# A two-layer conditioned kernel: its prologue with mean and variance from products with ones, two load queues, rounded rank biases and folds by batch

### What does this kernel compute?

```python
def layer0(x, ada_emb, base_up, base_down, ln_gamma, ln_beta, W1, bias1, W2, bias2):
    mu = jnp.mean(ada_emb, axis=-1, keepdims=True)
    var = jnp.mean(jnp.square(ada_emb - mu), axis=-1, keepdims=True)
    c = (ada_emb - mu) / jnp.sqrt(var + LN_EPS) * ln_gamma + ln_beta
    h = jax.nn.gelu(c @ W1 + bias1, approximate=False)
    w = h @ W2 + bias2
    a1, b1, a2, b2 = [t.reshape(B, D, R) for t in jnp.split(w, 4, axis=-1)]
    u = jnp.einsum('btd,bdr->btr', x, a2)
    mid = jnp.einsum('btd,dl->btl', x, base_down) + jnp.einsum('btr,blr->btl', u, b2)
    mid = jax.nn.gelu(mid, approximate=False)
    v = jnp.einsum('blr,btl->btr', b1, mid)
    out = jnp.einsum('btl,kl->btk', mid, base_up) + jnp.einsum('bkr,btr->btk', a1, v)
    return x + out
...
    for e in range(E):
        h = jax.nn.gelu(context_c @ ew1[e] + eb1[e], approximate=True)
        y = h @ ew2[e] + eb2[e]
        out = out + w_be[:, e][:, None, None] * mask[e][None, :, None] * y
    shared = jax.nn.gelu(context_c @ sw1 + sb1, approximate=True) @ sw2 + sb2
    return out + shared
...
    x = x + layer0(x, cond, ...)
    x = x + layer1(x, cond, ...)
```

### Which lines change?

- cond's mean and its sum of squares come from products of a matrix of ones with cond and with its squared, centred values, on TensorE; the copy of cond on every partition (256 KB of the first transfer) goes, as do VectorE's statistics.
- W1 and the rank biases are loaded from ScalarE's queue, the rest from SyncE's.
- The rank biases are split into a rounded part and a rest, and are added by two products of rounded values behind the rank products instead of ahead of them by one fp32 product. Both stages have own places in PSUM.
- The products of ones are 7 + 2 + 4 ahead of the product with W1 (14 before) and 3 + 2 + 2 + 2 behind it (8 + 4 + 5 + 2 + 1 before).
- Stage 0's folds and effective weights come by batch: both halves of batch 0 first; the last fold comes after `mid_high(1)` and `mid_low(0)`.
- In layer 0 ScalarE computes each GELU twice, once into the rounded part; VectorE's rounding copy goes.
- VectorE's last two writes are in reverse order (342 columns, then 170), each with a store of its own.

```diff
 
 FOLDS = [(0, 0), (0, 1), (1, 0), (1, 1)]
 
+EFFS = [[(0, 0), (1, 0), (0, 1), (1, 1)], FOLDS]
+
...
@@ -53,8 +55,7 @@
 C_GBIAS = C_GATEW + THIRDS * KT * E
 C_EBIAS = C_GBIAS + 3 * E
 C_SBIAS = C_EBIAS + BIASES * E
-C_CROW = C_SBIAS + BIASES
-SMALLC = C_CROW + B * D
+SMALLC = C_SBIAS + BIASES
 
 CHUNK = RANK * KT * P
...
@@ -90,8 +91,7 @@
         base_w = sb("base_w", [P, KT, D])
         eff = sb("eff", [P, 2, KT, P])
 
-        stats = sb("stats", [P, B, 6])
-        moments = sb("moments", [P, B, 2])
+        squares = sb("squares", [P, KT, B])
         rstd = sb("rstd", [P, B])
         cnorm = sb("cnorm", [P, KT, B])
...
@@ -125,11 +125,16 @@
         idx_down = sb("idx_down", [P, E])
 
 
-        sb("pad", [P, 216])
+        sb("pad", [P, 232])
         x = sb("x", [P, BLOCKS, KT, N])
         x_hi = sb("x_hi", [P, BLOCKS, KT, N], f32r)
         x_lo = sb("x_lo", [P, BLOCKS, KT, N], f32r)
         landing = sb("landing", [P, PAIRS, PIECE])
+
+        third = ExitStack()
+        aux_hi = sb("aux_hi", [RANK, AUXC], f32r, stack=third)
+        aux_lo = sb("aux_lo", [RANK, AUXC], f32r, stack=third)
+        third.close()
         wa_hi = sb("wa_hi", [P, PAIRS, PIECE], f32r)
         wa_lo = sb("wa_lo", [P, PAIRS, PIECE], f32r)
...
@@ -159,7 +164,9 @@
         down_ps = pb("down_ps", [P, 2 * KT, N])
         HC_PS = up_ps[:, 0, 0:KT * B]
         MOD_PS = up_ps[:, 1, 0:B * 2 * E]
-        LRA_PS, LRB_PS = down_ps[:, 0, 0:D], down_ps[:, 1, 0:D]
+        LRA_PS = [down_ps[:, stage, 0:D] for stage in range(2)]
+        LRB_PS = [down_ps[:, stage, D:2 * D] for stage in range(2)]
+        MEAN_PS, VAR_PS = up_ps[:, 2, 0:B], up_ps[:, 2, B:2 * B]
         EFF_PS = [down_ps[:, 2 + b, :] for b in range(B)]
         SPIN_PS = up_ps[:, 3, 0:P]
...
@@ -231,8 +248,6 @@
         @block.sync
         def _(sp):
             sp.dma_start(par[:, :], small).then_inc(s_small, 16)
-            sp.dma_start(w1s[:, :, :], w1).then_inc(s_w1, 16)
-            sp.dma_start(auxs[:, :], aux).then_inc(s_aux, 16)
 
             def load_w2(stage, c):
...
@@ -273,9 +288,15 @@
             for n, (unit, blk) in enumerate(VISITS):
                 if unit and (unit - 1) % TOPK == TOPK - 1:
                     for k in range(KT):
-                        sp.wait_ge(s_evac, MID_TILES + n * KT + k + 1)
-                        sp.dma_start(out[:, blk, k, :], x[:, blk, k, :]).then_inc(s_out, 16)
-            sp.wait_ge(s_out, 16 * BLOCKS * KT)
+                        if n == len(VISITS) - 1 and k == KT - 1:
+                            for i, (_, lo, hi) in enumerate(reversed(PARTS[blk % HALVES])):
+                                sp.wait_ge(s_evac, MID_TILES + n * KT + KT + i)
+                                sp.dma_start(out[:, blk, k, lo:hi],
+                                             x[:, blk, k, lo:hi]).then_inc(s_out, 16)
+                        else:
+                            sp.wait_ge(s_evac, MID_TILES + n * KT + k + 1)
+                            sp.dma_start(out[:, blk, k, :], x[:, blk, k, :]).then_inc(s_out, 16)
+            sp.wait_ge(s_out, 16 * (BLOCKS * KT + 1))
 
         @block.gpsimd
...
@@ -297,10 +318,13 @@
         @block.scalar
         def _(act):
             a = nc.scalar
+            act.dma_start(w1s[:, :, :], w1).then_inc(s_w1, 16)
+            act.dma_start(auxs[:, :], aux).then_inc(s_aux, 16)
             a.preload_act_table(ACT.Sqrt)
             act.wait_ge(s_const, 1)
             act.wait_ge(s_var, 1)
-            a.activation(rstd[:, :], moments[:, :, 1], ACT.Sqrt, bias=eps[:, 0:1]).then_inc(s_std, 1)
+            a.activation(rstd[:, :], VAR_PS, ACT.Sqrt, bias=eps[:, 0:1],
+                         scale=1.0 / D).then_inc(s_std, 1)
             a.preload_act_table(ACT.Gelu)
             act.wait_ge(s_hc, 1)
...
@@ -315,27 +339,29 @@
             def rank_a(stage):
                 act.wait_ge(s_lra, stage + 1)
                 for b in range(B):
-                    last = a.activation(lr_a[:, b, :], LRA_PS, ACT.Identity,
+                    last = a.activation(lr_a[:, b, :], LRA_PS[stage], ACT.Identity,
                                         scale=par[:, C_ROWS + b:C_ROWS + b + 1])
                 last.then_inc(s_lra_sb, 1)
 
             def rank_b(stage, lh):
                 act.wait_ge(s_lrb, KT * stage + lh + 1)
                 n = slice(lh * P, (lh + 1) * P)
-                a.activation(lr_b[:, n], LRB_PS[:, n], ACT.Identity).then_inc(s_lrb_sb, 1)
+                a.activation(lr_b[:, n], LRB_PS[stage][:, n], ACT.Identity).then_inc(s_lrb_sb, 1)
 
             def x_half(blk):
                 act.wait_ge(s_x[blk], 16)
                 a.activation(x_hi[:, blk, :, :], x[:, blk, :, :], ACT.Identity).then_inc(s_xhi, 1)
 
-            def gelu_pair(pair, func, bias):
-                if pair >= 2:
-                    act.wait_ge(s_split, pair - 1)
+
+
+            def gelu_mid(blk):
+                if blk >= 2:
+                    act.wait_ge(s_split, blk - 1)
                 for j in range(2):
-                    act.wait_ge(s_up, 2 * pair + j + 1)
-                    a.activation(act_out[:, pair % 2, j, :], up_ps[:, 2 * (pair % 2) + j, :], func,
-                                 **bias(j)).then_inc(s_gelu, 1)
-
+                    act.wait_ge(s_up, 2 * blk + j + 1)
+                    src = up_ps[:, 2 * (blk % 2) + j, :]
+                    a.activation(mid_hi[:, blk, j, :], src, ACT.Gelu)
+                    a.activation(act_out[:, blk % 2, j, :], src, ACT.Gelu).then_inc(s_gelu, 1)
 
             def gelu_ring(g, bias):
                 pair = MID_PAIRS + g
@@ -349,22 +375,19 @@
                     a.activation(act_out[:, pair % 2, j, :], src, ACT.Gelu_apprx_tanh,
                                  **bias(j)).then_inc(s_gelu, 1)
 
-            def no_bias(j):
-                return {}
-
             rank_a(0)
             rank_b(0, 0)
             rank_b(0, 1)
             x_half(0)
             x_half(1)
-            gelu_pair(0, ACT.Gelu, no_bias)
+            gelu_mid(0)
             x_half(2)
-            gelu_pair(1, ACT.Gelu, no_bias)
+            gelu_mid(1)
             act.wait_ge(s_fold, B * KT)
             rank_a(1)
+            x_half(3)
+            gelu_mid(2)
             rank_b(1, 0)
-            x_half(3)
-            gelu_pair(2, ACT.Gelu, no_bias)
             rank_b(1, 1)
 
             def weight_hi(unit, q):
...
@@ -432,16 +455,12 @@
                 return a.unsqueeze(2).to_broadcast([P, KT, B])
 
             dve.wait_ge(s_small, 16)
-            for b in range(B):
-                at = C_CROW + b * D
-                last = v.bn_stats(stats[:, b, :], par[:, at:at + D])
-            step(last)
-            for b in range(B):
-                last = v.bn_aggr(moments[:, b, :], stats[:, b, :])
-            last.then_inc(s_var, 1)
             cond = par[:, C_COND:C_COND + KT * B].rearrange("p (k b) -> p k b", k=KT)
-            dve.wait_ge(s_var, 1)
-            step(v.tensor_tensor(cnorm[:, :, :], cond, over_k(moments[:, :, 0]), ALU.subtract))
+            dve.wait_ge(s_mean, 1)
+            step(v.scalar_tensor_tensor(cnorm[:, :, :], over_k(MEAN_PS), -1.0 / D, cond, ALU.mult,
+                                        ALU.add))
+            v.tensor_tensor(squares[:, :, :], cnorm[:, :, :], cnorm[:, :, :],
+                            ALU.mult).then_inc(s_square, 1)
             step(v.tensor_tensor(cnorm[:, :, :], cnorm[:, :, :],
                                  over_b(par[:, C_GAMMA:C_GAMMA + KT]), ALU.mult))
             dve.wait_ge(s_std, 1)
@@ -456,6 +475,12 @@
                     .rearrange("p r (k m n) -> p r k m n", k=KT, n=RANK)[:, :, :, 0:B, 0])
             v.tensor_copy(diag, hcond[:, :, :].unsqueeze(1)
                           .to_broadcast([P, RANK, KT, B])).then_inc(s_diag, 1)
+
+            dve.wait_ge(s_aux, 16)
+            v.tensor_copy(aux_hi[:, :], auxs[:, :]).then_inc(s_auxhi, 1)
+            dve.wait_ge(s_auxhi, 1)
+            v.tensor_tensor(aux_lo[:, P:], auxs[:, P:], aux_hi[:, P:].bitcast(fp32),
+                            ALU.subtract).then_inc(s_auxlo, 1)
 
             dve.wait_ge(s_silu, 1)
             timew = par[:, C_TIMEW:C_TIMEW + KT * 2 * E].rearrange("p (k n) -> p k n", k=KT)
@@ -472,9 +497,9 @@
 
             def effective(stage, lh, b):
                 dve.wait_ge(s_base[stage], 16)
-                dve.wait_ge(s_fold, stage * B * KT + FOLDS.index((lh, b)) + 1)
+                dve.wait_ge(s_fold, fold_at(stage, lh, b))
                 n = slice(lh * P, (lh + 1) * P)
-                at = stage * B * KT + FOLDS.index((lh, b)) + 1
+                at = eff_at(stage, lh, b)
                 if at > 1:
                     dve.wait_ge(s_eff, at - 1)
...
@@ -491,13 +516,6 @@
                 v.tensor_tensor(x_lo[:, blk, :, :], x[:, blk, :, :],
                                 x_hi[:, blk, :, :].bitcast(fp32), ALU.subtract).then_inc(s_xlo, 1)
 
-            def split_pair(pair, hi, lo):
```

(111 more changed lines are left out.)

### What did one profiled run look like?

How to read it: one execution, slowest core, us unless ns; L and a number is a source line. 1 busy time by engine, 2 the same in 40 slices (tenths; PEclk the granted TensorE clock), 3 DMA queues, 4 the chain that set the end, 5 groups by cost and what they waited for, 6 DMA issues and landing times.

```text
span 315.5 us, 3959 instructions
## 1 busy us (share of the span) xinstructions
PE 311.1 (99%) x1562; PEld 256.2 (81%) x1562; DVE 140.0 (44%) x220; ACT 167.3 (53%) x276; POOL 1.4 (0%) x22
## 2 busy tenths in 40 slices
PE   8999999999999999999999999999999999999995
PEld 8777878888888888888888888888888888888884
DVE  2058699846546423427132464234272332412332
ACT  3433588873565635475544756364765445353630
POOL 1000000000000000000000000000000000000000
PEclk9999999999999999999999999999999999999999
DMA  7999700003421400032200224010010000000101
GB/s 209 419 402 422 292 4 0 2 0 92 174 69 66 133 2 0 0 118 84 68 0 2 68 68 133 2 66 0 0 69 0 0 2 0 0 1 2 66 0 66
DMA packets 6370, 24.46 MB, mean 78 GB/s; under 512 B 712, under 2 KB 712, under 8 KB 5328
## 3 DMA queue, kind: packets, MB, share of 16 engines
q1 hardware_dynamic: 6352, 24.22, 21.0%
HBM read 22.12 MB, written 2.10 MB: 77 GB/s over the span
## 4 chain that ended last, share of the span: by engine, by line
PE 99%; DVEq 0%; DVE 0%; issue 0%; POOL 0%; POOLq 0%
PE down_ps L697 15%; PE down_ps L698 15%; PE down_ps L699 15%; PE up_ps L698 14%; PE up_ps L697 14%; PE up_ps L699 14%; PE up_ps L704 4%; PE down_ps L714 3%; PE up_ps L793 1%; PE up_ps L802 1%; PE down_ps L741 1%; PE up_ps L794 1%; PE down_ps L708 1%; PE up_ps L751 0%; PE up_ps L762 0%; DVEq L72 0%
## 5 line engine op out<-in xcount | busy, mean ns | idle before, releaser
L663 DVE TENSOR_TENSOR h_lo<-act_out,h_hi 128x1024 fp32r<-128x1024 f32 x48 | 58.8, 1225 | 146.3 <-ACT act_out L349 146.3
L348 ACT ACTIVATE h_hi<-up_ps,bias_sel 128x512 fp32r<-128x512 f32 x64 | 44.2, 690 | 81.7 <-PE up_ps L699 81.4
L697 PE MATMUL up_ps<-x_hi,wa_lo 128*128 128x512 f32 x128 | 49.9, 390 | 0.0
L699 PE MATMUL up_ps<-x_lo,wa_hi 128*128 128x512 f32 x128 | 49.8, 389 | 0.0
L698 PE MATMUL up_ps<-x_hi,wa_hi 128*128 128x512 f32 x128 | 49.8, 389 | 0.0
L699 PE MATMUL down_ps<-h_lo,wa_hi 128*128 128x512 f32 x128 | 49.8, 389 | 0.0
L697 PE MATMUL down_ps<-h_hi,wa_lo 128*128 128x512 f32 x128 | 49.8, 389 | 0.0
L698 PE MATMUL down_ps<-h_hi,wa_hi 128*128 128x512 f32 x128 | 49.8, 389 | 0.0
L349 ACT ACTIVATE act_out<-up_ps,bias_sel 128x512 f32<-128x512 f32 x64 | 43.6, 682 | 0.0
L348 ACT ACTIVATE h_hi<-up_ps,par 128x512 fp32r<-128x512 f32 x32 | 22.1, 692 | 30.3 <-PE up_ps L699 30.1
L697 PEld LDWEIGHTS up_ps<-x_hi,wa_lo 128*128 128x128 f32 x128 | 24.0, 188 | 5.0
(11 more groups left out here) (127 smaller groups left out, 340.4 us busy)
## 6 DMA issues: line engine op xcount, KB each, us to landing
landing<-experts SPq DMA_DIRECT2D x20, 512.0 KB, 4.1
w<-w SPq DMA_DIRECT2D x8, 1024.0 KB, 15.5
x<-xT SPq DMA_DIRECT2D x4, 512.0 KB, 16.1
yT<-x SPq DMA_DIRECT2D x8, 256.0 KB, 2.0
par<-small SPq DMA_DIRECT2D x1, 313.0 KB, 3.4
w1s<-w SPq DMA_DIRECT2D x1, 256.0 KB, 3.7
base_w<-base SPq DMA_DIRECT2D x1, 256.0 KB, 9.8
w1s<-base SPq DMA_DIRECT2D x1, 256.0 KB, 21.1
```

Of the source, the lines that this page charges most:

```text
L348: a.activation(h_hi[:, g % RING, j, :], src, ACT.Gelu_apprx_tanh, **bias(j))
L663: v.tensor_tensor(h_lo[:, g % RING, :, :], act_out[:, g % 2, :, :], h_hi[:, g % RING, :, :].bitcast(fp32), ALU.subtract).then_inc(s_split, 1)
L697: mm(dst, w_lo, v_hi, start=start, stop=False)
L699: return mm(dst, w_hi, v_lo, start=False, stop=stop)
```

### What were the times without the change?

| what | before |
|---|---|
| time, median of 3 runs | 317.28 us (316.65 to 317.8) |
| the profiled execution: its time / its span | 317.31 us / 315.5 us |
| PE busy (TensorE's matmuls) | 311.1 us, 99% |
| ACT busy (ScalarE) | 167.3 us, 53% |
| DVE busy (VectorE) | 140.0 us, 44% |
| the first transfer, `par` | 313.0 KB, 3.4 us from issue to landing |
| a chunk of W2 | 1,024.0 KB |

### What was predicted before the run?

TensorE was taken to set the time. Gross savings were 4.0 us; layer 0 starting 3.6 us earlier, less 1.5 us of waits, left 2.1 us net, plus perhaps 0.1 us from the last store: 315.2 us, range 313.8 to 316.5.

### Faster or slower?

New time over old: 1.0064, so slower.

| what | before | changed |
|---|---|---|
| median (lowest to highest), 21 runs each | 316.85 us (316.59 to 317.8) | 320.09 us (316.38 to 321.54) |
| runs of the changed kernel | | 6 at 316.38 to 316.67, 15 at 319.86 to 321.54 |
| the profiled execution's span | 315.5 us | 319.3 us |
| PE busy (TensorE) | 311.1 us, 99% | 314.2 us, 98% |
| ACT busy (ScalarE) | 167.3 us, 53% | 171.2 us, 54% |

The ratio is 1.0064, with a 95% interval of 1.0038 to 1.0090: slower, though by less than 2%. It is lower than the quotient of the two medians, 1.0102, because it averages both groups of the changed kernel's runs and leaves out the ones more than 1.5% above its fastest. The two groups of the changed kernel are the main thing to explain: nothing lies between 316.67 and 319.86 us, while all runs of the kernel before lie within 1.2 us. The profiled execution belongs to the upper group.

What follows compares the result with a forecast made beforehand.

Steps and rivals of the forecast that it cites:

- the new start: Kernel start: 14 fillers become 13 with four tiny products between them and two more TensorE-VectorE handoffs; claimed about even.
- strongest rival: First 10 us of rank products and folds: fewer fillers leave gaps, TensorE stays slow; 319.3 us, slower given 0.04.
- the loads of W2: Rank products: W2 chunks pace them, 2.6 us each; stage 0's fourth lands at about 15.2 us instead of 15.9.
- Eleven fillers less: Behind cond's product with W1: fillers go from 20 to 9, claimed to remove 2.7 us.
- layer 0 at about 18.5 us: Start of layer 0, after the fourth chunk's fold, VectorE's sum and rounding of x: claimed 3.6 us earlier.
- Rounding the rank biases: Rank biases: 2.3 us now, estimated 1.0 us as rounded single passes, so 1.3 us less.
- ScalarE's second GELU: Layer 0: about 4.4 us more ScalarE work delays other steps, so TensorE waits about 1.5 us.
- the forecast's 2.1 us: Start of the layer-0 down products: claimed net gain of 2.1 us, with the same packed work from there on.

### Why was the prediction wrong?

The forecast was 315.2 us, faster with a chance of 0.85. Measured were 320.09 us against 316.85 us.

**The main cause.** The change cuts the unbroken run of filler products at the kernel's start from 14 to 7 and puts products of only 2 columns (the sums for cond's mean and variance) among the rest, and behind that start TensorE reaches its fast rate at 15.7 us instead of 6.1 us in the two profiled executions (by the first clock record of each trace). A filler takes 0.48 us at the slow rate and 0.25 us at the fast one, and everything in the prologue, which TensorE fills without a gap, is stretched with it. That 15 of 21 runs were so late is read from their times, which fall into two groups 4.1 us apart (means 320.6 and 316.5 us). The widening of the four products shows the cause best: with 128 columns of the same values in each, and order, waits and fillers as they were, the kernel took 316.96 us, 316.71 to 317.38 us in all 10 runs, the rate rose at 6.9 us, and layer 0 started at 19.48 us instead of 23.11 us. With the statistics back on VectorE and 14 fillers in one piece it took 316.18 us (315.99 to 316.50 us, 6 runs); with seven more fillers ahead of the narrow products, 318.43 us. The kernel before with the new statistics alone got the late group too (3 of 12 runs at 323 us and one at 319.9 us, beside 8 at 318 us). In an execution of the faster group with the same start (its kernel has ten more fillers behind the product with W1) the rate rose at 4.6 us, and the fillers behind the mean's products took 0.27 us each; in the changed kernel's late one they took 0.53 us.

The Trainium skill, in "TensorE: Matmul & The Clock Gate", section "What's actually happening", says that "the default state is throttled, and activity releases the throttle"; the trace agrees, with 0.48 us a filler first and 0.25 us later. The same section also says that the point of release varies by ±500 ns from run to run. It does vary here, but by more: in four profiled executions, of four kernels that start with 14 fillers in one piece, the fillers took 4.72, 5.82, 6.00 and 6.34 us, and the rate rose at 3.8, 6.1, 6.5 and 7.2 us.

**The step that failed.** The forecast put the new start at nothing: "At the start 14 fillers become 13 with four tiny products between them, which is about even." It counted records and durations, and treated the products as equal; behind the products of 2 columns the fast rate came 9.6 us later in the profiled execution. The forecast named a late fast rate as its strongest rival, at 319.3 us, but gave it 0.04 and the wrong condition: it looked for gaps, from having fewer fillers. That its 319.3 us came near the late group is luck: it priced a slow filler at 0.416 us, the mean of 14 across the rise, where one takes 0.48 us, and a slow stretch over the rank products and folds, where the slow stretch ended within the rank products. There are no gaps in the slow stretch (TensorE is busy for 2.00 of 2.00 us from 7 to 9 us), and putting ten fillers back behind the product with W1 left both groups in place, 318.1 to 318.5 us and 321.7 to 322.1 us, 5 runs each.

With the rate in time the start was nearer to even. In the early execution the product with W1 started at 7.16 us, 0.35 us later than the 6.81 us before; with the widened products, where the rate rose 2.3 us later, at 8.17 us. VectorE's own statistics, with 256 KB more to load for them, let it start at 7.01 us. What the two handoffs between TensorE and VectorE cost in this was not separated.

**A premise that failed beside it.** The forecast let the loads of W2 pace the rank products and worked out layer 0's start from their landing, and not from the product with W1. The loads did not pace them: in three kernels with the same order and fillers behind it the product with W1 started at 7.01, 8.17 and 9.98 us, and layer 0 at 18.32, 19.48 and 21.30 us, 11.3 us later each time. What is lost at the start arrives whole at layer 0.

**What held.** Eleven fillers less behind the product with W1 are 2.7 us less. From that product to the first of layer 0 it took 15.3 us before and 11.3 us with the fast rate in time, 4.0 us less; the rest of the 4.0 us is mostly work that moved into layer 0 and is given back there (stage 1's biases, 1.15 us, and a fold, 0.4 us). The forecast asked for layer 0 at about 18.5 us; with the statistics back on VectorE it was 18.32 us, but by TensorE's own work and not by the loads. The part from layer 0's second product to the end stayed as it was, 275.8 and 276.0 us.

**Two terms that were mis-sized.** Rounding the rank biases was to save 1.3 us. By the rows the six pairs of rounded products cost 2.3 us, as much as the fp32 products of the kernel before (1.05 + 0.62 + 0.62). That is because b's bias is now added in halves: in fp32 and in halves it is 2.9 us, and with one fp32 product in place of each pair, statistics on VectorE in both, the kernel was slower by 0.7 us (316.87 against 316.18 us), or by 1.1 us with each taken against the kernel before beside it. And layer 0 up to its second product was to give 1.5 us back, through waits for ScalarE's second GELU. It gave back 2.6 us (20.2 against 17.6 us), but TensorE hardly waits there: two gaps of 0.1 and 0.24 us. ScalarE's work in this stretch grew by 3.6 us (8.1 to 11.7 us), not 4.4 us. The rows show 1.15 us of stage 1's biases and a fold of 0.4 us moved into this stretch, and the rest lies in more changes of kind of product, whose first takes 0.50 us where the next take 0.23 us. This split of the 2.6 us is argued from the rows; no run took the second GELU out.

The account closes with the fast rate in time (the widened products), against the profiled execution before: 1.4 us later at the product with W1, 4.0 us won behind it, 2.6 us given back in layer 0, together zero; the measured ratio to the kernel before is 0.9998 (0.9988 to 1.0007). The six early runs of the changed kernel itself are only 0.4 us below the kernel before (medians 316.46 and 316.85 us). So even without the late rate the forecast's 2.1 us were not there.

**What stays open.** Why the late rate comes in 15 of 21 runs of the changed kernel, in 5 of 10 with the fillers behind put back, and in 3 or 4 of 12 of the kernel before with this part alone, was not settled; the numbers of runs are too small to tell these shares apart. One reading fits the rows but is not shown: the small products stand at 4.3 to 6.9 us, and in the traced executions with fillers or wide products in that place the rate rose at 3.8 to 7.2 us. Where it rose at 4.6 us the small products had hardly begun; an execution whose rise was due later would have met them first. One early execution with this start was traced, too few to tell.

### What carries over to other kernels?

Where filler products are there to bring TensorE to its fast rate, keep their first run whole and full-width, and put small products behind it or widen them: here 2 columns against 128 made about 4 us in most runs, at the same duration of the products themselves. After any change at a kernel's start, time one product of a known kind at several points of the trace, since neither the busy share nor the printed column of the granted clock showed the slow stretch, and look at the single runs, not the median alone. Count a delay ahead of the first real product in full as long as TensorE's own work sets the pace behind it. Moving small statistics from VectorE to TensorE did not pay here even in the early runs: 0.1 to 0.2% below the kernel before, against 0.3% with the statistics left on VectorE.

### What did the runs show of the hardware?

- A product of ones with 128 columns takes 0.48 us at TensorE's slow rate and 0.25 us at the fast one. The traces' clock records start only at the rise (15.7 us in the late execution, 6.1 us in the kernel before), and the printed column reads 1.00 ahead of them too.
- Behind an unbroken run of fillers, or of fillers and wide products, the rate rose at 3.8, 6.1, 6.5, 6.9 and 7.2 us in five executions; with products of 2 columns from 4.3 us on it rose at 4.6, 15.7 and 16.3 us in three.
- Products of 2 columns keep TensorE as busy in the records as products of 128 (0.87 and 0.89 us for four records at the slow rate), yet only the kernels with them had runs of the late group: 15 of 21, 5 of 10 and 3 of 12, against none of 10 with the wide ones and none of 6 with 14 fillers ahead of the narrow ones.
- A change in kind of product costs: a rounded bias product of 128 columns takes 0.25 us as the first of its kind and the next 0.11 us, so a pair of rounded products (0.36 us) is hardly cheaper than one fp32 product (0.41 us). At 256 columns it is 0.43 against 0.62 us.
